# Projection matmuls placed by deadline over the attention steps, and the division by the row sums moved from GpSimd to VectorE

## The edit

fill_plan first notes for each step how many fills must be done by then (need), and then spreads the fills at the steepest rate that a deadline ahead asks for. It also lets the attention steps take fills of the output projection from FIRST[30] + 7 on only once every query is due. The multiplication by the reciprocal sums (apply) goes from GpSimd's program to VectorE's, five steps after a group's last step, ahead of that step's mask; the semaphore gp_att becomes ve_att.

```diff
 
 def fill_plan():
 
-    cost = []
+
+    cost, need = [], []
     for n, (gi, kt) in enumerate(STEPS):
         h = GROUPS[gi][1]
         cost.append(0.1 + 0.9 * (512 - first_col(h, kt)) / 512 + (1.8 if n == LAST[gi] else 0.0))
-    until = FIRST[31] - 3
-    total = sum(cost[:until])
-    plan, pos, spent = [], 16, 0.0
+        need.append(max([16] + [16 * (JOB_AT[("q",) + GROUPS[gj]] + 1) for gj in range(32) if FIRST[gj] <= n + 3]))
+    plan, pos, want = [], 16, 16.0
     for n, (gi, kt) in enumerate(STEPS):
-        spent += cost[n]
-        want = 16 + (16 * NQKV - 16) * min(1.0, spent / total)
-        for gj in range(32):
-            if FIRST[gj] <= n + 3:
-                want = max(want, 16 * (JOB_AT[("q",) + GROUPS[gj]] + 1))
-        ahead = min(gi + NQ - 1, 31)
-        want = min(want, 16 * (JOB_AT[("q",) + GROUPS[ahead]] + 1), 16 * NQKV)
-        if n >= FIRST[30] + 7:
-            want = max(pos, 16 * NQKV) + 4
-        want = max(pos, int(want))
-        plan.append([(x // 16, x % 16) for x in range(pos, want)])
-        pos = want
+        rate, ahead = 0.0, 0.0
+        for m in range(n, NS):
+            ahead += cost[m]
+            rate = max(rate, (need[m] - pos) / ahead)
+        want = max(want, pos) + rate * cost[n]
+        last = min(gi + NQ - 1, 31)
+        top = min(16 * (JOB_AT[("q",) + GROUPS[last]] + 1), 16 * NQKV)
+        if n >= FIRST[30] + 7 and need[n] == 16 * NQKV:
+            want, top = max(pos, 16 * NQKV) + 4, 16 * (NQKV + 16)
+        stop = max(pos, need[n], min(int(want + 0.5), top))
+        plan.append([(x // 16, x % 16) for x in range(pos, stop)])
+        pos = stop
     rest = [(x // 16, x % 16) for x in range(pos, 16 * (NQKV + 16))]
     return plan, rest
 
...
         def drain(gi):
             v.wait_ge(pe_pv, LAST[gi] + 1)
             if gi >= 2:
-                v.wait_ge(gp_att, 2 * gi - 2)
+                v.wait_ge(ve_att, 2 * gi - 2)
             v.tensor_copy(out=xa_t[gi % 2][:, :], in_=pX[0]).then_inc(ve_dr, 1)
             v.tensor_copy(out=xb_t[gi % 2][:, :], in_=pX[1]).then_inc(ve_dr, 1)
 
+        def apply(gi):
+            p, h = GROUPS[gi]
+            v.wait_ge(sc_rec, gi + 1)
+            for a, src in ((0, xa_t), (1, xb_t)):
+                rows = slice(64 * a, 64 * a + 64)
+                v.tensor_tensor(out=at3[rows, p, 512 * h:512 * h + 512], in0=src[gi % 2][rows, :],
+                                in1=rec_t[gi % 2][rows, :], op=ALU.mult).then_inc(ve_att, 1)
+
         take(0)
-        for n in range(NS + 2):
+        for n in range(NS + 6):
             if n < NS:
                 for j, k in FILLS[n]:
                     if k == 15:
                         take(j)
-            if n >= 2:
+            for gi in range(32):
+                if LAST[gi] + 5 == n:
+                    apply(gi)
+            if 2 <= n < NS + 2:
                 if on_diagonal(n - 2):
                     mask(n - 2)
                 if n - 2 == LAST[STEPS[n - 2][0]]:
...
         g.memset(vpair[:, :, :, 64:128], 1.0).then_inc(gp_ones, 1)
         g.memset(vpair[:, :, :, 128:192], 1.0).then_inc(gp_ones, 1)
 
-        def apply(gi):
-            p, h = GROUPS[gi]
-            g.wait_ge(sc_rec, gi + 1)
-            for a, src in ((0, xa_t), (1, xb_t)):
-                rows = slice(64 * a, 64 * a + 64)
-                g.tensor_tensor(out=at3[rows, p, 512 * h:512 * h + 512], in0=src[gi % 2][rows, :],
-                                in1=rec_t[gi % 2][rows, :], op=ALU.mult).then_inc(gp_att, 1)
-
         next_q, next_o = WQ, 0
         order_o = list(range(8, 16)) + list(range(8))
         for gi in range(32):
...
                 m = order_o[next_o]
                 g.dma_start(out=wo_t[m][:, :], in_=dwo[m]).then_inc(wo_in[m], 16)
                 next_o += 1
-            apply(gi)
         assert next_q == 16 and next_o == 16
 
         def round1(h, m):
             g.wait_ge(ve_f, NQKV + 16 * h + m + 1)
             if h == 0 and m == 0:
-                g.wait_ge(gp_att, 64)
+                g.wait_ge(ve_att, 64)
             if 16 * h + m >= 2:
                 g.wait_ge(pe_st, 16 * h + m - 1)
             g.tensor_copy(out=rb_t[m % 2][:, :], in_=r3[h][:, m, :]).then_inc(gp_rb, 1)
```

More of the change, by code:

```diff
@@ L329, in build_program @@
     ve_scl, ve_k, ve_f, ve_mask, ve_dr = sem("ve_scl"), sem("ve_k"), sem("ve_f"), sem("ve_mask"), sem("ve_dr")
+    ve_att = sem("ve_att")
     ve_mean1, ve_msq1, ve_var1 = sem("ve_mean1"), sem("ve_msq1"), sem("ve_var1")
@@ L334, in build_program @@
         sem("ve_y"))
-    gp_ones, gp_att, gp_rb, gp_sub = sem("gp_ones"), sem("gp_att"), sem("gp_rb"), sem("gp_sub")
+    gp_ones, gp_rb, gp_sub = sem("gp_ones"), sem("gp_rb"), sem("gp_sub")
     xb = xbuf.rearrange("p (t n) -> p t n", t=16)
@@ L386, in job @@
                     if m == 0:
-                        t.wait_ge(gp_att, 64 if h == 1 else 2 * (GROUP_AT[(15, 0)] + 1))
+                        t.wait_ge(ve_att, 64 if h == 1 else 2 * (GROUP_AT[(15, 0)] + 1))
             if h == 1 and kind != "o" and k in (0, 8):
@@ L629, in reciprocal @@
             if gi >= 2:
-                s.wait_ge(gp_att, 2 * gi - 2)
+                s.wait_ge(ve_att, 2 * gi - 2)
             rec = rec_t[gi % 2]
@@ L652, in square1 @@
             if h == 0 and m == 0:
-                s.wait_ge(gp_att, 64)
+                s.wait_ge(ve_att, 64)
             if 16 * h + m >= 2:
```

## The computation

```python
q = (x @ Wq.T).reshape(B, Q, 32, 64)
k = (x @ Wk.T).reshape(B, Q, 8, 64)       # repeated 4 times over the heads
v = (x @ Wv.T).reshape(B, Q, 8, 64)
scores = einsum('bqhd,bkhd->bhqk', q, k) / sqrt(64)     # causal mask
out = einsum('bhqk,bkhd->bqhd', softmax(scores), v).reshape(B, Q, -1) @ Wo.T
x = layernorm(x + out)
h = fwht(x * SU_ug) / 64
h = silu(h @ W_gate.T * sg) * (h @ W_up.T * su)
x = layernorm(x + (fwht(h * SU_dp) / 64) @ W_down.T * sd)
```

## The kernel as it stood

| | |
|---|---|
| time, median of 3 runs | 2124.72 us |
| the profiled execution's own time | 2125.42 us |
| span of its slowest core (all: 2113.4 to 2123.8 us) | 2123.8 us |
| granted TensorE clock, mean of the cores | 0.947 to 0.952 |
| TensorE (PE) busy | 1915.9 us (90%) |
| VectorE (DVE) busy | 405.8 us (19%) |
| ScalarE (ACT) busy | 482.4 us (23%) |
| GpSimd (POOL) busy | 286.3 us (13%) |

### Profiler output for the unedited kernel

One profiled execution on the slowest core, in us unless ns is written; L12 is line 12 of the kernel. 1 busy time (PEld: TensorE's weight loads), 2 busy tenths in 40 slices (PEclk: granted clock), 3 DMA queues, 4 the chain that ended last, 5 costly groups with the idle time before them and its releaser, 6 DMA issues.

```text
span 2123.8 us, 23999 instructions; the slowest of 8 cores (2113.4 to 2123.8 us)
## 1 busy us (share of the span) xinstructions
PE 1915.9 (90%) x8640; PEld 813.0 (38%) x8640; DVE 405.8 (19%) x624; ACT 482.4 (23%) x707; POOL 286.3 (13%) x388
## 2 busy tenths in 40 slices
PE   6878877789586799999999999999998999999994
PEld 2322222234232344444444444444443444444441
DVE  0222222322525101010101101010105200000008
ACT  0355455551122211111111111111114100000000
POOL 3122222222514000000000000000000000000000
PEclk9988888889898899999999999999999999999997
DMA  9314442050636798878887888778893255554434
GB/s 150 57 29 62 68 67 40 11 154 5 99 70 98 107 112 95 93 94 88 98 90 93 91 97 92 88 96 94 93 100 40 48 87 90 90 84 77 81 64 159
DMA packets 82545, 177.98 MB, mean 84 GB/s; under 512 B 9568, under 2 KB 42464, under 8 KB 82432
## 3 DMA queue, kind: packets, MB, share of 16 engines
q0 software_dynamic: 40032, 130.29, 46.6%
q1 hardware_dynamic: 42400, 46.16, 13.2%
HBM read 273.01 MB, written 12.58 MB: 134 GB/s over the span
## 4 chain that ended last, share of the span: by engine, by line
PE 80%; DMA 5%; DVE 5%; issue 4%; ACT 2%; POOL 2%; DVEq 0%; ACTq 0%; SPq 0%; POOLq 0%
PE ps L535 20%; PE ps L549 20%; PE ps L611 19%; PE ps L398 11%; PE ps L426 4%; DMA zin<-zst 4%; PE ps L411 2%; DVE zmix L846 2%; DMA wkv<-wkv 2%; ACT e L644 1%; PE ps L519 1%; POOL r L954 1%; DVE e L765 1%; PE ps L565 1%; DVE yt L874 1%
## 5 line engine op out<-in xcount | busy, mean ns | idle before, releaser
L535 PE MATMUL ps<-xm,wslot 128*128 128x512 bf16 x2048 | 468.7, 382 | 1.2 <-DVE xm L817 1.2
L549 PE MATMUL ps<-xm,wslot 128*128 128x512 bf16 x2048 | 467.6, 381 | 0.0
L611 PE MATMUL ps<-zmix,wslot 128*128 128x512 bf16 x2048 | 457.1, 379 | 0.9 <-DVE zmix L846 0.9
L535 PEld LDWEIGHTS ps<-xm,wslot 128*128 128x128 bf16 x2048 | 200.8, 98 | 245.2 <-issue 6.0
L549 PEld LDWEIGHTS ps<-xm,wslot 128*128 128x128 bf16 x2048 | 200.6, 98 | 243.0 <-issue 3.2
L611 PEld LDWEIGHTS ps<-zmix,wslot 128*128 128x128 bf16 x2048 | 199.9, 98 | 243.3 <-issue 1.8
L841 DVE SCALAR_TENSOR_TENSOR hact<-ps,fmisc,silu 128x512 bf16<-128x512 f32 x128 | 96.1, 751 | 804.5 <-ACT silu L703 804.5
L644 ACT ACTIVATE e<-ps 128x1024 bf16<-128x1024 f32 x192 | 151.4, 806 | 186.6 <-PE ps L411 184.2
L426 PE MATMUL ps<-e,vbuf 128*128 128x512 bf16 (+3 forms) x384 | 116.1, 393 | 75.6 <-DVE e L765 56.9
L703 ACT ACTIVATE silu<-ps,fmisc 128x512 f32<-128x512 f32 x128 | 87.9, 687 | 353.0 <-PE ps L549 353.0
L689 ACT CAST zt<-ps 128x512 bf16<-128x512 f32 x128 | 74.9, 585 | 369.5 <-PE ps L519 362.9
(11 more groups left out here) (86 smaller groups left out, 950.0 us busy)
## 6 DMA issues: line engine op xcount, KB each, us to landing
wslot<-wu POOLq DMA_DIRECT2D x68, 512.0 KB, 10.9
wslot<-wg POOLq DMA_DIRECT2D x68, 512.0 KB, 8.6
wslot<-wd POOLq DMA_DIRECT2D x64, 512.0 KB, 5.9
zmix<-zt SPq DMA_DIRECT2D x256, 64.0 KB, 8.2
wq<-wq POOLq DMA_DIRECT2D x16, 512.0 KB, 6.1
wo<-wo POOLq DMA_DIRECT2D x16, 512.0 KB, 7.8
r<-x SPq DMA_DIRECT2D x8, 1024.0 KB, 12.1
y<-yt SPq DMA_DIRECT2D x32, 256.0 KB, 3.5
```

The costliest lines, as they stand in the source:

```text
L535: mm = t.matmul(pU[i % 2], w93[at_u % SLOTS][:, k, :], xm3[half][:, k, :], start=(k == 0), stop=(k == 15))
L549: mm = t.matmul(pG[i % 2], w93[at_g % SLOTS][:, k, :], xm3[half][:, k, :], start=(k == 0), stop=(k == 15))
L611: mm = t.matmul(pU[d % 2], w93[at_d % SLOTS][:, v % 16, :], z3[half][:, v, :], start=(v == 0), stop=(v == 63))
```

## Expected

Attention was taken as bound by neither engine, with TensorE waiting for masks around projection blocks. Its 361 us would become 259 busy plus 48 idle plus some 6 lost overlap, 313, saving 48: 2077 us, range 2050 to 2110.

## Measured

The kernel now needs 2.6% less time.

The changed kernel takes 2070.86 us (median of 3 runs, lowest 2069.37) against 2124.72 us. The ratio is 0.974, with a 95% interval of 0.972 to 0.976: 2.6% faster.

A forecast was written before the change was run, and what follows sets the result against it.

The forecast's parts named there:

- the idle time: Attention stage, 105 to 466 us: about three fills a step cover the exponentials, and 48 of TensorE's 73 idle us stay.
- the clock: Attention stage: busier TensorE rises from clock 0.84 to about 0.94, so 288 us busy becomes 259, giving back 29 us.
- lost overlap: Attention stage: some 6 us added to the 307 us of busy and idle time, making 313.
- The early block: Near the start of attention: the block of 96 fills is only moved.
- The product on VectorE: Short groups: product ahead of the third mask waits for the reciprocal, some 1.5 us in each of 16, inside the 48.
- the last one's time: End of attention: GpSimd's product was hardly on the path, so its removal brings nothing but the last one.
- The other side: Attention: VectorE delays masks 3 to 4 us in 32 groups, idle 73 to 93, clock 0.84, 2145 us; within 2%: 0.43.

## Review

### Why the prediction was right, and where it wasn't

The main cause of the 2.6% is the even spreading of the projection matmuls over the attention steps. With the new fill plan alone, and the product left on GpSimd, the kernel took 2069.18 us (ratio 0.9747), the same as with the whole change (2070.86 us, 0.9743).

The attention stage, from the first score matmul to the last drain, went from 405.6 to 350.1 us for the same 1430 matmuls. The forecast was 2077 us. Its two main terms, the idle time and the clock, were right in kind and near in size; several smaller ones were off and cancel, and that the total came within 6 us is in part luck.

**The even fills cover the waits.** The prediction said that about three fills a step would lie under the exponentials, and that about 48 of 73 idle us would stay. It held: from 105 to 415 us TensorE is idle for 49.2 us. Over the whole attention stage its idle time fell from 79.3 to 53.7 us, and the waits for masks from 56.9 to 40.9 us. It is fills in nearly every step that count, not that they come early. With the whole change in, but each projection in one block of 16 matmuls at evenly spaced places ahead of its deadline, the kernel took 2158.61 us. With the product moved and the blocks left at their deadlines it took 2150.25 us.

**The clock.** The prediction gave it 29 us: 288 us of busy time at a clock of 0.84 is 243 us at full clock, and at 0.94 takes 259. The busy time from 105 to 415 us is 260.8 us. The clock rose further, to 0.97, where 243 us would take only 250, so the first step was sized too low: busy time times mean clock isn't the work at full clock. Gaps aren't the reason, as TensorE is busy for 102.5 of the stage's 119.5 us at half clock. But not all of a matmul's time follows the clock. The first fill behind a pair of scores takes 0.32 us at full clock and 0.54 at half, and only those that follow it double, from 0.216 to 0.426. With each matmul at half clock counted at the mean time of its like at full clock, the work from 105 to 466 us is about 248 us and not 243. By that estimate the clock cost 42 us of the stage before and 8 after, so it gave back about 34. The measured busy time of the same 1430 matmuls is 29.9 us less; the other 4 us went into the matmuls themselves, as told under lost overlap.

The Trainium skill, "TensorE: Matmul & The Clock Gate", section "HAM oscillation — how this bites in real kernels", takes half of the time at the low clock as its cost. By that rule the 99 us less at half clock (119.5 to 20.5) would be worth about 50 us, an estimate; the trace gives about 34, so the rule holds here only as an upper bound.

**Which of the two is the cause?** They come together, and the clock raised by spare work doesn't make the kernel faster. With one useless matmul in each of 137 steps of the kernel before, the clock of the stage rose from 0.85 to 0.94, and the kernel took the same time (ratio 1.0006, 0.9996 to 1.0017): about 24 us given back by the clock and 13.3 us less idle time were paid for with about 35 us of spare work. Where the work laid into the steps is needed anyway, it costs little extra, and both savings stay. The split of 29.9 and 25.6 us is read from the trace; no run here changed the clock without adding work.

**Lost overlap, 6 us.** The prediction added this term without saying where it comes from. It shows, a little smaller, inside the busy time: counted at full clock, the same 1430 matmuls take 284.0 us before and 288.4 after, about 4 us more. Busy and idle time together (260.8 + 49.2) make 310 us from 105 to 415 us, where the forecast had 313.

**The early block.** The prediction said that the 96 fills in one step near the start are only moved. They are broken up: the first ten steps hold 128 fills in both plans, now 7 to 25 in a step. It brought nothing, as the first three groups took 46.2 us before and 47.5 after, with 9 more fills in them.

**The product on VectorE.** The prediction charged it about 1.5 us in each of the 16 short groups (those of 4 steps), 24 us in all, because there it stands ahead of the third mask and waits for the reciprocal. It also said that taking it from GpSimd would bring nothing but the last one's time. The first price is that of the old plan: with the product moved and the fills as before, TensorE waits 22.9 us behind the third mask of the short groups, in 15 of the 16. With the fills spread it waits there 4.8 us in 8 groups, and with the product put behind the mask 1.0 us. The time doesn't change measurably by that (0.9741 against 0.9743). And on GpSimd the product was not free: with the fills spread and the product left there, a mask took 472 ns on average against 286, since masks that begin during GpSimd's multiplication end only with it. Even so TensorE's waits for masks were 38.8 us there and 40.9 with the product moved, so the two prices cancel. After the last group the handoff to the norm takes 6.2 us, not 7.5 (last value matmul at 411.44 to 417.67, before 461.97 to 469.44), the small gain that was foretold.

**The other side.** The prediction named as the strongest way to a slower kernel that VectorE, in order behind the reciprocal, delays masks while the clock stays low, with 2145 us. Its sum doesn't close: 3 to 4 us in each of 32 groups would be 96 to 128 us, where it adds 20. The mechanism shows when the product moves without the fills: 2150.25 us, with 77.4 us of waits for masks (56.9 before), 15.2 for drains (2.7 before), and a clock of 0.80. With the fills spread the same move costs nothing measurable; in nearly every step there are then some other matmuls to issue while a mask is late.

### What to carry to other kernels

- Filler work is worth most where it is cut to the size of the waits: two or three matmuls in most steps took 55 us off a stage where the same matmuls in blocks of 16 left both the gaps and the half clock. Look at the chain after a block, not at the block.
- Busy time at a low granted clock can be won back, but not with work made up for it. Compare the busy time of the same matmuls before and after. Busy time times mean clock came out too low for the work at full clock (243 against about 248 us), as part of each short run of matmuls takes the same time at either level.
- Test the parts of a combined change alone. Here one was the whole gain, and the other cost 1.4% by itself and nothing in company.

### What the runs showed of the hardware

VectorE's mask, which reads two SBUF operands, waits for a GpSimd product that is under way. In the trace of the kernel before:

```profile
225.85 1.25 POOL L923 TENSOR_TENSOR att<-xa,rec 64x512 bf16<-64x512 f32 x1 [13.80 <-ACT rec L635]
226.07 1.19 DVE L765 TENSOR_TENSOR e<-e,cst 128x256 bf16<-128x256 bf16 x1 [1.92 <-ACT e L644]
```

GpSimd ends at 227.10, the mask at 227.26; a free mask takes 0.29 us. All 15 masks that begin inside a product on this core end 0.15 us after it. The Trainium skill, "SBUF — State Buffer", section "Who interferes with whom", says that a VectorE instruction with two SBUF inputs contends with a GpSimd instruction that reads SBUF, and that the ports they share are an exclusive lock. The trace agrees: the mask is stretched to just past the end of GpSimd's product and not merely slowed.

A run of fills behind a pair of scores costs about 0.1 us beside 0.22 us for each fill. Three rows of the changed kernel's chain show it, and the block of 16 with 3.57 us in the kernel before fits:

```profile
200.94 0.54 PE ps L399 x2
211.85 0.75 PE ps L399 x3
202.07 1.40 PE ps L399 x6
```

One spare matmul in each step without a fill raised the stage's mean clock from 0.85 to 0.94, and a second one no further (0.93): most of the time at half clock (119.5 to 44.4 us) could be had back for about 35 us of work, which was still too dear.
